# Two attention passes and a recurrent cell on one core: another order of items in the second pass, a last cell rounded in halves, first bias sums on another engine

## The chip, the core and the metric

The kernel runs on one core of a Trainium2 chip. Its engines are TensorE (PE, with weight loads shown as PEld), VectorE (DVE), ScalarE (ACT), GpSimd (POOL) and SyncE (SP, which here only issues DMAs). Each runs its own instructions in order and waits for the others by semaphores. The metric is the device time of one execution in microseconds (us); lower is better. Three runs of the kernel before took 4418.53, 4421.33 and 4421.95 us.

## The reference

Input x is 32 sequences of 512 tokens and 256 channels in float32. The layers come in this order, each on a normalised x and added to x:

```python
x = x + attn_a(norm(x))     # 16 heads of 16, causal; keys and values shared by the heads
x = x + ffn(norm(x))
x = x + attn_b(norm(x))     # 16 heads of 16, causal, full q, k, v
x = x + ffn(norm(x))

def ffn(x):                 # the 32 sequences are the steps of a recurrence over 512 rows
    c = broadcast(in_c)
    for xt in x:
        f = sigmoid(xt @ wf.T + c @ uf.T + bf)
        i = sigmoid(xt @ wi.T + c @ ui.T + bi)
        g = tanh(xt @ wc.T + c @ uc.T + bc)
        c = f * c + i * g
    return tanh(x @ wo.T + c @ uo.T + bo)   # c of the last step only
```

So the output of each ffn needs the cell after all 32 sequences.

## The kernel before, in words

There are two passes, A (attn_a and the first recurrence) and B (the output of the first ffn, attn_b, the second recurrence), and a last stage that makes the output. A pass takes the sequences one a step, in a software pipeline: step b works on sequences b + 2 (loads and normalisation), b + 1 (projections), b (scores) and b - 1 (output of the attention, recurrence). Steps -2 to 1 and 30 to 32 are unrolled, 2 to 29 are one hardware loop; step 32 only finishes sequence 31.

A step has 44 units, 11 for each of four groups of four heads. At each unit `u`, PE computes scores for the exponentials, `e{u}` (L1039), ACT takes the exponentials (`exps`, L676), POOL zeroes the masked triangle (`mask`, L533). All else is in items, and their places are written by hand in TABLES (L93): for each engine, which items follow unit u. An engine runs its items in just that order. The items that matter here:

- `x`: the next of 44 score blocks for the row maxima (PE, L1025); DVE takes the maximum (L811), in two PSUM banks.
- `p{g}.{q}`: probabilities times values of group g, in four parts, p.0 of units 0 to 3 of the group, p.1 of 4 to 7, p.2 of 8 and 9, p.3 of unit 10 (L1052). p waits for POOL's masks.
- `m`, `y`, `yT`, `o`, `sT`, `xT`, `q`, `k`, `v`: transposes and projections. `a{i}` and `g{i}`: the six gate products with the input and with the cell; `h0`, `h1`: x @ wo. All these fill two PSUM banks (ps_w) in turn: an item waits until the item two before it was copied out (`claim`, L973).
- ACT: `g{i}` gate (L689), `n` copy of an attention sum (L685), `s0` rounding of the cell to its high part c_h (L698), `h0`, `h1` copies to h_out, `q+`, `k+` second parts (L646), `t0`, `t1` tanh of the ffn output in pass B.
- DVE: `c0`, `c1` cell sums (L869), `s1` low part c_l of the cell (L880), `po` residual and norm, `lx` norm of the next x, `xT`, `yT` low parts (L805).
- POOL: `b0`, `b1` add the cell's term of the ffn output (c_bias) to h_in, `r0`, `r1` add its tanh to x_in (L577), `q+`, `k+` third parts (L544), `w` moves values.
- SP: `hst` stores h_out, `load`, `hload`, `st`, `wq`, `wk`, `d` move data for the next steps.

After each pass PE multiplies the last cell by uo into two banks (`BIAS`, end of the file) and DVE adds bo, which gives c_bias. Before pass B's first norm, DVE also sets the cell back to in_c (`first_state`, L772). After pass B, SP loads x and h rows for the last stage (from L451 on), in which DVE adds c_bias, ACT takes tanh and POOL adds x.

Of the kernel before, what the change touches and what calls it, by code (L numbers as in the profile page):

```python
# [80 lines left out]
for _items, _off in (("lx0 lx1 lx2 lxr lx3 lx4 xT0 xT1 load hload b0 b1 t0 t1 r0 r1 x2st", 2),  # L81
# [63 lines left out]
def items_of(name, engine, u):  # L145
    return TABLES[name][engine].get(u, "").split()
# [95 lines left out]
def build(nc, x, wts, cols, bo_rows, out):  # L242
    ctx = ExitStack()
    with ctx:
# [271 lines left out]
        def _(pool):  # L516
# [82 lines left out]
            def step(ph, b0, b, w):  # L599
                for u in range(UA):  # L600
                    if happens(f"e{u}", b0):
                        mask(ph, b, u)
                    for use in items_of(ph.name, "POOL", u):
                        if happens(use, b0):
                            item(ph, b, w, use)
# [569 lines left out]
```

## Time and profile before

| | |
|---|---|
| median of three runs | 4421.33 us |
| profiled execution | 4419.06 us |
| its span from first to last instruction | 4417.3 us |
| PE busy | 4122.6 us, 93% of the span |
| DVE, ACT, POOL busy | 3459.9, 2504.5, 1778.3 us |
| granted TensorE clock, mean | 0.965 of full speed |

The span begins with the first instruction and ends with the last; 1.8 us of the execution's own time lie outside it. Pass A ends at some 2070 us of the span, pass B at some 4283 us, and the last stage takes the rest. Busy time of PE is from the modelled ends of pipelined matmuls, so that a row's duration is longer than the time to the next matmul's start.

### The profile page before, as it was taken

The numbers are of one execution on the slowest core, as the hardware profiler recorded it, in microseconds if no ns is written. First come the engines' busy times: TensorE is split into PE (matmuls) and PEld (weight loads), VectorE is DVE, ScalarE is ACT, GpSimd is POOL, SyncE is SP. The second block draws the span as 40 slices with busy tenths as digits, with TensorE's granted clock in tenths as the row PEclk, the third lists the DMA queues.
The fourth block names the chain that finished last, engine by engine and source line by source line (L and its number), as shares of the span: only waits on it lengthen the run. The fifth ranks groups of instructions, "written<-read, shape, count | busy, mean of one in ns | idle before, by whom it ended". The sixth has DMA issues, their size and how long they took to land.

```text
span 4417.3 us, 112536 instructions
## 1 busy us (share of the span) xinstructions
PE 4122.6 (93%) x29072; PEld 2674.5 (61%) x29072; DVE 3459.9 (78%) x11788; ACT 2504.5 (57%) x5027; POOL 1778.3 (40%) x3727
## 2 busy tenths in 40 slices
PE   5999999999999999996899999999999999999960
PEld 2566666666666666655466666666666666666540
DVE  6888888888888888873677878878877877877737
ACT  3566556665566656662455655655665665665532
POOL 3343333333333333331344444444444444444318
PEclk7999999999999999997799999999999999999985
DMA  3222222222222222221444444444444444444329
GB/s 97 78 84 77 79 78 85 84 76 80 77 85 85 76 80 77 86 70 42 124 122 119 120 121 119 120 121 120 122 120 118 120 121 118 119 123 119 86 103 378
DMA packets 357851, 467.07 MB, mean 106 GB/s; under 512 B 54272, under 2 KB 306688, under 8 KB 357760
## 3 DMA queue, kind: packets, MB, share of 16 engines
q1 hardware_dynamic: 357760, 466.02, 36.3%
q8 instruction: 38, 0.62, 0.1%
q14 instruction: 53, 0.43, 0.0%
HBM read 286.00 MB, written 177.73 MB: 105 GB/s over the span
## 4 chain that ended last, share of the span: by engine, by line
PE 84%; issue 6%; ACT 4%; POOL 3%; DVE 2%; DMA 1%; SPq 0%; ACTq 0%; POOLq 0%; DVEq 0%
PE ps_w L969 39%; PE ps_y L1062 14%; PE ps_max L1035 13%; PE ps_exp L1047 11%; PE ps_w L985 6%; ACT probs L682 2%; POOL ks L615 1%; POOL qs L615 1%; PE ps_w L1087 1%; DVE ps_max L820 1%; POOL probs L541 1%; ACT y_raw L687 0%; ACT xT_h L632 0%; PE ps_w L1020 0%; DMA scratch<-parts 0%
## 5 line engine op out<-in xcount | busy, mean ns | idle before, releaser
L820 DVE CUSTOM_DVE_ANT_0 ps_max<-ps_max,neg_mask 128x512 f32<-128x512 f32 (+3 forms) x4096 | 1934.9, 511 | 582.1 <-PE ps_max L1035 570.8
L682 ACT ACTIVATE probs<-ps_exp 128x512 f32<-128x512 f32 (+1 forms) x2816 | 1454.0, 558 | 530.7 <-PE ps_exp L1047 460.7
L541 POOL TENSOR_SCALAR_AFFINE_SELECT probs<-probs 128x128 f32<-128x128 f32 (+2 forms) x2816 | 1009.3, 369 | 1632.7 <-ACT probs L682 1610.3
L1035 PE MATMUL ps_max<-ks,qs 96*128 96x512 bf16 (+3 forms) x4096 | 987.4, 307 | 45.9 <-DVE row_max L820 30.9
L1047 PE MATMUL ps_exp<-qs,ks 98*128 98x512 bf16 (+3 forms) x4096 | 899.1, 302 | 5.7 <-ACT probs L682 2.7
L1062 PE MATMUL ps_y<-probs,v_sb 128*32 128x512 f32 (+3 forms) x8192 | 702.7, 443 | 30.4 <-POOL probs L541 30.0
L1035 PEld LDWEIGHTS ps_max<-ks,qs 96*128 96x128 bf16 x4096 | 330.4, 98 | 568.9 <-DVE row_max L820 288.1
L820 DVE DVE_READ_ACCUMULATOR2_ANT row_max<- 128x1 f32 x4096 | 572.8, 140 | 0.0
L1047 PEld LDWEIGHTS ps_exp<-qs,ks 98*128 98x128 bf16 x4096 | 360.1, 98 | 324.1 <-ACT probs L682 109.9
L694 ACT ACTIVATE gate<-ps_w,col 128x512 f32<-128x512 f32 x384 | 263.3, 686 | 499.6 <-PE ps_w L969 499.6
L549 POOL TENSOR_TENSOR parts<-rest,parts 128x512 bf16<-128x512 f32 x224 | 266.3, 1189 | 322.1 <-ACT parts L649 322.1
L1062 PEld LDWEIGHTS ps_y<-probs,v_sb 128*32 128x32 f32 x8192 | 193.3, 109 | 298.7 <-issue 128.7
L969 PE MATMUL ps_w<-tT_h,wh 128*128 128x512 f32 x768 | 341.2, 444 | 4.6 <-DVE tT_l L808 4.2
L969 PE MATMUL ps_w<-c_h,wh 128*128 128x512 f32 x768 | 341.1, 444 | 0.0
L969 PE MATMUL ps_w<-wh,tT_h 128*128 128x256 f32 x1024 | 310.5, 303 | 4.5 <-DVE tT_l L808 3.2
L969 PE MATMUL ps_w<-tT_l,wh 128*128 128x512 f32 x768 | 304.7, 397 | 0.0
L969 PE MATMUL ps_w<-c_l,wh 128*128 128x512 f32 x768 | 304.1, 396 | 0.0
L969 PE MATMUL ps_w<-tT_h,wl 128*128 128x512 f32 x768 | 303.5, 395 | 0.0
L969 PE MATMUL ps_w<-c_h,wl 128*128 128x512 f32 x768 | 303.0, 394 | 0.0
L969 PE MATMUL ps_w<-wl,tT_h 128*128 128x256 f32 x1024 | 286.4, 280 | 0.0
L969 PE MATMUL ps_w<-wh,tT_l 128*128 128x256 f32 x1024 | 285.9, 279 | 0.0
L643 ACT ACTIVATE parts<-ps_w 128x512 bf16<-128x512 f32 x224 | 133.4, 596 | 247.3 <-PE ps_w L969 231.5
(111 smaller groups left out, 6562.1 us busy)
## 6 DMA issues: line engine op xcount, KB each, us to landing
scratch<-parts SPq DMA_DIRECT2D x576, 128.0 KB
qs<-scratch SPq DMA_DIRECT2D x256, 192.0 KB, 3.0
qs<-scratch SPq DMA_DIRECT2D x256, 128.0 KB, 3.1
x_dram<-x_new SPq DMA_DIRECT2D x64, 512.0 KB, 3.7
ks<-scratch SPq DMA_DIRECT2D x128, 192.0 KB, 3.5
x_in<-x SPq DMA_DIRECT2D x32, 512.0 KB, 3.8
qs<-scratch SPq DMA_DIRECT2D x256, 64.0 KB, 3.0
x_res<-x SPq DMA_DIRECT2D x32, 512.0 KB, 3.9
```

Of the source, the lines that this page charges most:

```text
L541: pool.affine_select(out=pr, in_=pr, compare_op=ALU.is_ge, fill=0.0, base=0, pattern=[[0, k], [1, P]], channel_multiplier=-1).then_inc(S[" ...
L549: pool.tensor_tensor(part[:, 2 if unit % 2 == 0 else 0, :], rest[:, at % 2, :], part[:, 1, :], ALU.subtract).then_inc(S["part3"], 1)
L615: pool.tensor_tensor(x_c[i], x_c[i], h_c[i], ALU.add).then_inc(sum_c, 1)
L643: act.activation(parts[:, at % 2, 0 if unit % 2 == 0 else 2, :], ps_w[:, w.slot(use), :], ACT.Copy, scale=SCALE if unit % 2 == 0 else 1.0) ...
L682: act.activation(probs[:, P_AT[u], 0:used], ps_exp[:, E_AT[u], 0:used], ACT.Exp)\
L694: act.activation(gate[:, g, m, :], ps_w[:, w.slot(use), :], ACT.Tanh, bias=col[:, 2 * g + m:2 * g + m + 1], scale=0.5 if g < 2 else 1.0)\
L820: ins = dve.tensor_tensor_reduce(out=bank, in0=bank, in1=neg_mask[:, T - width:T], scale=1.0, scalar=LOWEST, op0=ALU.add, op1=ALU.max, acc ...
L969: ins = pe.matmul(dst, a, b, start=first and i == 0, stop=last and i == n - 1)
L985: ins = pe.transpose(bank[:, b * P:(b + 1) * P], src[:, b, k * P:(k + 1) * P], ident[:, :])
L1035: ins = pe.matmul(bank, qs[0:ROWS, 4 * g + j, qb * P:(qb + 1) * P], ks[0:ROWS, 4 * g if ph.shared else 4 * g + j, 0:width], start=True, st ...
L1047: ins = pe.matmul(ps_exp[:, E_AT[u], i * width:(i + 1) * width], ks[0:ROWS + 2, 4 * g if ph.shared else 4 * g + j, kb * P:(kb + 1) * P], q ...
L1062: ins = pe.matmul(ps_y[32 * j:32 * j + 32, T - width:T], v_sb[:, kb, g, v:v + 32], probs[:, P_AT[g * NU + unit], i * width:(i + 1) * width ...
```

## The change

1. TABLES: pass B's places are all new on the five engines; in pass A, PE's `x`, `y3`, `g3` move by a unit at three places. The other engines of A stay.
2. In step 32 of each pass (`b == NB`), PE and ACT run `h0` and `h1` behind all else.
3. In step 32, the cell is rounded in two halves: ACT makes the high part of half 0 right behind gate g5 and that of half 1 at `s0`; DVE makes the low parts in two instructions. The products of the last cell with uo are split: both banks' terms of half 0 first, then those of half 1.
4. In pass B's steps -2 and -1, POOL's `b0`, `b1`, `r0`, `r1` go to DVE, behind unit 16, and `first_state(1)` is moved from between the passes to step -1, ahead of them.

```diff
     "B": {
-        "ACT": {2: "n3 q0 k0", 3: "yT0", 4: "q0+ yT1", 6: "m1", 8: "k0+", 9: "q1", 11: "v0 k1 sT0 m2 sT1",
...
+        "ACT": {0: "q0", 1: "n3 m1", 2: "q0+", 3: "k0 yT0", 5: "yT1 k0+ v0", 6: "q1", 8: "q1+ v1 k1",
...
+EARLY = (-2, -1)
...
+LAST_THERE = ("h0", "h1")
+def items_of(name, engine, u, b):
+    items = TABLES[name][engine].get(u, "").split()
+    if b == NB and engine in ("PE", "ACT"):
+        items = [item for item in items if item not in LAST_THERE]
+        if u == UA - 1:
+            items += LAST_THERE
+    return items
...
-                        if happens(use, b0):
+                        if happens(use, b0) and not (b0 in EARLY and use in ("b0", "b1", "r0", "r1")):
                             item(ph, b, w, use)
...
+            def half_state_high(ph, n, m):
+                wait(act, ph, "c_sum", n, 3 * m + 3)
+                act.activation(c_h[:, m, :], cell[:, m, :], ACT.Copy)\
+                    .then_inc(half_high if m == 0 else S["c_new"], 1)
...
+                    if not ph.shared and b0 in EARLY and u == UA // 2 - 6:
+                        if b0 == EARLY[-1]:
+                            first_state(1)
+                        for i in range(2):
+                            add_bias(ph, b + OFF["b0"], i)
+                        for i in range(2):
+                            add_output(ph, b + OFF["r0"], i)
...
-                if ph.shared:
-                    first_state(1)
...
+                banks = [claim(w, use) for use in BIAS]
+                pe.wait_ge(half_low, 1 if ph.shared else 2)
+                for i in range(len(BIAS)):
+                    bias_part(banks[i], i, 0, by_rows=not ph.shared)
                 wait(pe, ph, "c_low", NB - 1, 1)
                 for i, use in enumerate(BIAS):
-                    filled(by_token(claim(w, use), i, c_h, c_l, U_O, by_rows=not ph.shared), w, use)
+                    filled(bias_part(banks[i], i, 1, by_rows=not ph.shared), w, use)
```

What moves in the order of the instructions is shown at three places. REGISTER_ALU and ISA rows prepare waits. The first is ACT in pass B's loop, before, units 33 to 36, where the cell is rounded (c_h); m_part is the item m0:

```order
L673 ACTIVATE m_part<-ps_w 16x128
L339 ISA
L701 ACTIVATE c_h<-cell 128x1024
L339 REGISTER_ALU
L682 ACTIVATE probs<-ps_exp 128x512
L339 REGISTER_ALU
L682 ACTIVATE probs<-ps_exp 128x512
L339 REGISTER_ALU
L682 ACTIVATE probs<-ps_exp 128x512
```

The same rounding on ACT in the changed loop, units 39 to 41; h_out is item h1, xT_h is xT1:

```order
L697 ACTIVATE probs<-ps_exp 128x384
L755 ACTIVATE h_out<-ps_w 128x512
L354 ISA
L716 ACTIVATE c_h<-cell 128x1024
L354 REGISTER_ALU x2
L697 ACTIVATE probs<-ps_exp 128x384
L357 REGISTER_ALU
L647 ACTIVATE xT_h<-ps_w 128x512
```

The rounding stood ahead of the exponentials of units 34 to 36, which p3.0 needs; now it stands ahead of that of unit 40, which p3.1 needs.

The second place is ACT early in the loop of B, before; parts from ps_w are q0 and k0, tT_h is yT0, parts from rest is q0+:

```order
L643 ACTIVATE parts<-ps_w 128x512
L342 REGISTER_ALU
L643 ACTIVATE parts<-ps_w 128x512
L339 REGISTER_ALU
L682 ACTIVATE probs<-ps_exp 128x512
L632 ACTIVATE tT_h<-ps_w 128x512
L339 REGISTER_ALU x2
L682 ACTIVATE probs<-ps_exp 128x384
L649 ACTIVATE parts<-rest 128x512
```

The same stretch of ACT after; parts from ps_w is k0 alone, the two tT_h are yT0 and yT1, and the 384 wide rows are units 4 and 5:

```order
L658 ACTIVATE parts<-ps_w 128x512
L357 REGISTER_ALU
L647 ACTIVATE tT_h<-ps_w 128x512
L354 REGISTER_ALU x2
L697 ACTIVATE probs<-ps_exp 128x384
L354 REGISTER_ALU
L697 ACTIVATE probs<-ps_exp 128x384
L647 ACTIVATE tT_h<-ps_w 128x512
```

Now yT0 comes ahead of unit 4's exponential, and units 4 and 5 come ahead of yT1.

The third place is DVE between the passes and in B's steps -2 and -1, before; c_bias is the sum with bo, the four L838 rows are the splits of q0, k0, q1, k1:

```order
L948 TENSOR_TENSOR c_bias<-ps_w,c_bias 128x512 x2
L775 MEMSET cell 128x1024
L778 TENSOR_SCALAR cell<-cell,col 128x512 x2
L781 CAST c_h<-cell 128x1024
L783 TENSOR_TENSOR c_l<-cell,c_h 128x1024
L788 BN_STATS stats<-x_in 128x6 x4
L796 BN_AGGR mean_var<-stats 128x2 x4
L802 TENSOR_SCALAR xn<-x_in,mean_var,rstd 128x256 x4
L808 TENSOR_TENSOR xT_l<-ps_w,xT_h 128x512 x2
L838 SCALAR_TENSOR_TENSOR rest<-ps_w,parts 128x512 x4
L820 ISA ps_max,row_max<-ps_max,neg_mask 128x512
```

DVE in the same stretch after; the h_in and x_in rows are the sums that POOL made:

```order
L989 TENSOR_TENSOR h_in<-h_in,c_bias 128x512 x2
L996 TENSOR_TENSOR x_in<-x_in,h_in 128x512 x2
L813 BN_STATS stats<-x_in 128x6 x4
L821 BN_AGGR mean_var<-stats 128x2 x4
L827 TENSOR_SCALAR xn<-x_in,mean_var,rstd 128x256 x4
L833 TENSOR_TENSOR xT_l<-ps_w,xT_h 128x512 x2
L863 SCALAR_TENSOR_TENSOR rest<-ps_w,parts 128x512 x4
L800 MEMSET cell 128x1024
L803 TENSOR_SCALAR cell<-cell,col 128x512 x2
L806 CAST c_h<-cell 128x1024
L808 TENSOR_TENSOR c_l<-cell,c_h 128x1024
```

The cell's first state moved from ahead of the first norm to behind the four splits, and the sums stand where it was and again behind it, ahead of the first maximum.

## Rows read from the trace of the kernel before

**Rows 1.** Busy times in ten steps of pass B's loop, instruction counts in brackets.

```profile
2600.00:3260.30 660.30, 652.13 (x4683) 433.09 (x4682) 528.79 (x1832) 392.70 (x790) 294.15 (x601) 1.00 0.43 120
```

**Rows 2.** Chain that ended last, one step of B: start, length, what.

```profile
3027.87 1.41 PE ps_w L969 x12
...
3029.46 0.22 PE ps_exp L1047
...
3035.99 1.00 PE ps_y L1062 x8
...
3038.30 0.44 PE ps_w L985 x4
...
3104.33 0.44 PE ps_w L985 x4
```

**Rows 3.** Timeline late in a step: start, length, engine, instruction, in brackets idle before.

```profile
3040.76 1.04 ACT L701 ACTIVATE c_h<-cell 128x1024 fp32r<-128x1024 f32 x1
...
3042.40 0.29 POOL L541 TENSOR_SCALAR_AFFINE_SELECT probs<-probs 128x128 f32<-128x128 f32 x1 [1.28 <-ACT probs L682]
...
3042.77 1.22 DVE L883 TENSOR_TENSOR c_l<-cell,c_h 128x1024 fp32r<-128x1024 f32 x1
3042.88 1.26 POOL L541 TENSOR_SCALAR_AFFINE_SELECT probs<-probs 128x128 f32<-128x128 f32 x1 [0.18 <-ACT probs L682]
...
3043.85 0.33 PE L1035 MATMUL ps_max<-ks,qs 96*128 96x384 bf16 x1
...
3043.98 0.57 ACT L734 ACTIVATE h_out<-ps_w 128x512 f32<-128x512 f32 x1
...
3044.46 0.57 ACT L632 ACTIVATE xT_h<-ps_w 128x512 fp32r<-128x512 f32 x1
...
3044.88 1.06 PE L1062 MATMUL ps_y<-probs,v_sb 128*32 128x512 f32 x8 [0.71 <-POOL probs L541]
3044.94 0.84 ACT L682 ACTIVATE probs<-ps_exp 128x384 f32<-128x384 f32 x2
```

**Rows 4.** Timeline early in a step, PE at units 5 and 6.

```profile
3055.76 0.60 PE L985 MATMUL ps_w<-ident,tok 128*128 128x128 f32 x4
...
3056.42 0.34 PE L1035 MATMUL ps_max<-ks,qs 96*128 96x384 bf16 x1
...
3056.60 0.33 PE L1047 MATMUL ps_exp<-qs,ks 98*128 98x384 bf16 x1
...
3056.97 0.66 PE L985 MATMUL ps_w<-ident,tok 128*128 128x128 f32 x4
...
3057.55 1.07 PE L1062 MATMUL ps_y<-probs,v_sb 128*32 128x512 f32 x8
```

**Rows 5.** Timeline between the passes, from the cell's first state to the first norm.

```profile
2071.32 0.91 DVE L775 MEMSET cell<- 128x1024 f32 x1 [0.35 <-DVE c_bias L948]
...
2072.30 2.67 POOL L591 TENSOR_TENSOR h_in<-h_in,c_bias 128x512 f32<-128x512 f32 x2 [37.98 <-DMA h_in<-ha_dram]
2073.60 0.63 ACT L729 ACTIVATE h_in<-h_in 128x512 f32<-128x512 f32 x1 [9.32 <-POOL h_in L591]
...
2079.05 1.39 DVE L788 BATCH_NORM_STATS2 stats<-x_in 128x6 f32<-128x256 f32 x4
```

**Rows 6.** Timeline of DVE in pass A, first and last instruction of its first state.

```profile
120.44 0.91 DVE L775 MEMSET cell<- 128x1024 f32 x1
...
123.07 1.23 DVE L783 TENSOR_TENSOR c_l<-cell,c_h 128x1024 fp32r<-128x1024 f32 x1
```

**Rows 7.** Timeline of DVE in pass B's step -1.

```profile
2104.55 0.69 DVE L838 SCALAR_TENSOR_TENSOR rest<-ps_w,parts 128x512 f32<-128x512 f32 x1 [3.71 <-ACT parts L643]
2109.75 0.70 DVE L820 CUSTOM_DVE_ANT_0 ps_max<-ps_max,neg_mask 128x512 f32<-128x512 f32 x1 [4.51 <-PE ps_max L1035]
```

**Rows 8.** Timeline of pass B's end and the start of the last stage.

```profile
4276.62 0.37 SPq L429 DMA_DIRECT2D hb_dram<-h_out  x1
...
4300.59 5.82 DVE L956 TENSOR_TENSOR probs<-probs,c_bias 128x1024 f32<-128x1024 f32 x3 [16.44 <-DMA probs<-hb_dram]
```

More of the change, by code:

```diff
@@ L111 @@
     "B": {
[16 rows of a table removed]
[16 rows of a table added]
+               41: "hst"},
     },
@@ L160 @@
         for _u in range(UA):
-            for _item in items_of(_ph, "PE", _u):
+            for _item in items_of(_ph, "PE", _u, _b):
                 if _item in BANKED and happens(_item, _b):
@@ L438, in step @@
                 for u in range(UA):
-                    for use in items_of(ph.name, "SP", u):
+                    for use in items_of(ph.name, "SP", u, b0):
                         if happens(use, b0):
@@ L602, in step @@
                         mask(ph, b, u)
-                    for use in items_of(ph.name, "POOL", u):
-                        if happens(use, b0):
+                    for use in items_of(ph.name, "POOL", u, b0):
+                        if happens(use, b0) and not (b0 in EARLY and use in ("b0", "b1", "r0", "r1")):
                             item(ph, b, w, use)
@@ L740, in step @@
                         exps(ph, b, u)
-                    for use in items_of(ph.name, "ACT", u):
-                        if happens(use, b0):
+                    for use in items_of(ph.name, "ACT", u, b0):
+                        if use == "s0" and b0 == NB:
+                            half_state_high(ph, b + OFF[use], 1)
+                        elif happens(use, b0):
                             item(ph, b, w, use)
+                        if use == "g5" and b0 == NB:
+                            half_state_high(ph, b + OFF[use], 0)
             steps(act, pass_a, step)
@@ L884, in state_low, with half_state_low @@
                     .then_inc(S["c_low"], 1)
+            def half_state_low(ph, n, m):
+                if m == 0:
+                    dve.wait_ge(half_high, 1 if ph.shared else 2)
+                else:
+                    wait(dve, ph, "c_new", n, 1)
+                dve.tensor_tensor(c_l[:, m, :], cell[:, m, :], c_h[:, m, :].bitcast(F32), ALU.subtract)\
+                    .then_inc(half_low if m == 0 else S["c_low"], 1)
             def item(ph, b, w, use):
@@ L927, in step @@
                         take_max(ph, b + OFF[f"x{v}"], v)
-                    for use in items_of(ph.name, "DVE", u):
-                        if happens(use, b0):
+                    for use in items_of(ph.name, "DVE", u, b0):
+                        if use == "s1" and b0 == NB:
+                            for m in range(KC):
+                                half_state_low(ph, b + OFF[use], m)
+                        elif happens(use, b0):
                             item(ph, b, w, use)
@@ L939, in step, with add_bias, add_output @@
                             dve.wait_ge(S["c_low"], 1)
+            def add_bias(ph, n, i):
+                half = h_in[:, 2 * i:2 * i + 2, :]
+                wait(dve, ph, "hb_loaded", n, 16)
+                dve.tensor_tensor(half, half, c_bias[:, 2 * i:2 * i + 2, :], ALU.add).then_inc(S["hb_sum"], 1)
+            def add_output(ph, n, i):
+                half = x_in[:, 2 * i:2 * i + 2, :]
+                wait(dve, ph, "x_loaded", n, 16)
+                wait(dve, ph, "h_tanh", n, i + 1)
+                dve.tensor_tensor(half, half, h_in[:, 2 * i:2 * i + 2, :], ALU.add).then_inc(S["x2_sum"], 1)
             for ph in (pass_a, pass_b):
@@ L986, in turn, with by_token, bias_part @@
                 return ins
-            def by_token(bank, i, hi, lo, tile, by_rows=False):
+            def by_token(bank, i, hi, lo, tile):
+                for b in range(2):
+                    at = 2 * i + b
+                    blk = slice(at * P, at * P + P)
+                    ins = exact(bank[:, b * C:(b + 1) * C],
+                                [(hi[:, k, blk], lo[:, k, blk], wh[:, 512 * tile + k * C:512 * tile + (k + 1) * C],
+                                  wl[:, 512 * tile + k * C:512 * tile + (k + 1) * C]) for k in range(KC)])
+                return ins
+            def bias_part(bank, i, k, by_rows):
+                cut = slice(512 * U_O + k * C, 512 * U_O + (k + 1) * C)
                 for b in range(2):
@@ L994, in by_token @@
                     ins = exact(bank[:, b * C:(b + 1) * C],
-                                [(hi[:, k, blk], lo[:, k, blk], wh[:, 512 * tile + k * C:512 * tile + (k + 1) * C],
-                                  wl[:, 512 * tile + k * C:512 * tile + (k + 1) * C]) for k in range(KC)])
+                                [(c_h[:, k, blk], c_l[:, k, blk], wh[:, cut], wl[:, cut])], k + b == 0, k + b == KC)
                 return ins
@@ L1121, in step @@
                         scores_exp(ph, b, u)
-                    for use in items_of(ph.name, "PE", u):
+                    for use in items_of(ph.name, "PE", u, b0):
                         if use == "x":
```

3 lines of the change are left out of this document (1 added, 2 removed), and 42 rows, old and new, of the table TABLES.

## The prediction

> **What bounds the kernel now.** I read the busy times by stretch first, then the chain of waits over one step, then the timeline at each place where PE stands still. In ten steps of pass B's loop PE is busy for 652.1 of 660.3 us, at the full clock (the granted clock reads 1.00, the 2.4 GHz level) [rows 1]. So a step is PE's own work plus a small sum of waits. The chain of waits repeats itself: the same four transposes stand in it at 3038.30 and at 3104.33, so a step of B is 66.03 us [rows 2]. No PE work is added or dropped in a step; only waits can go or come.
>
> The waits of a step I take from start times, because the ends of matmuls are modelled. Late in the step, p3.0 starts at 3044.88, 1.03 us after the maximum block ahead of it at 3043.85 [rows 3]. A block of that width takes 0.18 us where nothing stops PE (3056.42 to 3056.60) [rows 4]. So p3.0 waits 0.85 us, for POOL's mask. The reader should see why: ACT rounds the cell (1.04 us) ahead of three exponentials that p3.0 needs, and one mask takes 1.26 us instead of 0.29 [rows 3].
>
> Early in the step there are three smaller ones [rows 4]: the block at 3056.42 starts 0.66 us after four transposes began, which take 0.44 [rows 2], so 0.22; the next transposes start 0.37 us after a block of 0.18, so 0.19; and p0.0 starts 0.58 us after four transposes, so 0.14. Together 0.55. A step of B has 0.85 + 0.55 = 1.40 us that another order could remove, and that is the upper bound of its gain.
>
> **Part 1, the order of pass B.** Of the waits before, p3.0's should go: it moves from unit 39 to 41 and the rounding moves behind the exponentials that it needs. The three early ones go too, as the items around them are all placed anew. What is late next? I follow three chains through the new order, with costs on PE of 0.22 us for a unit's block of 512, 256 or 128 columns, 0.18 for 384, 0.44 for four transposes, 1.00 for a p.0 [rows 2, 4]; on ACT, copies of 512 columns follow each other by 0.48 (3043.98, 3044.46, 3044.94), two exponentials of 384 columns take 0.84, so 0.42 each, and the rounding takes 1.04 [rows 3].
>
> First, p3.1. ACT takes unit 39's exponential when its scores are there (0.33, the length of such a block), 0.42, then h1's copy 0.48, the rounding 1.04. DVE's low part follows (1.22), beside which a mask of POOL that started 0.11 us later took 1.26 us: it ended 0.15 us after that low part. Unit 40's mask lands in the same place, so I end it 0.29 us after DVE: 0.33 + 0.42 + 0.48 + 1.04 + 1.22 + 0.29 and 0.10 for hand-overs is 3.88 us from e39 [rows 3]. PE has e39, e40, x18 (0.18 each), e41, x19, p3.0 (1.00), xT1 and y2 (0.44 each), e42, x20, e43 before p3.1: 0.54 + 5 x 0.22 + 1.00 + 0.88 = 3.52. Wait: 0.36.
>
> Rows 3 show that the mask was held; the Trainium skill has the reason, "SBUF — State Buffer", section "Who interferes with whom": a DVE instruction with two inputs in SBUF and a GpSimd instruction that reads SBUF share a port, and whichever issues second is blocked until the first ends. The trace agrees (1.26 against 0.29 us). By that rule this wait exists; without it the mask would follow its own exponential, PE would not wait at p3.1, and the sum below would be 10 us lower.
>
> Second, e7 needs unit 4's exponential, which on ACT now stands behind yT0's copy. From yT0's start: transposes 0.60 [rows 4], copy 0.48, exponential 0.42, hand-overs 0.10: 1.60. PE has yT0, x27, e6, yT1: 0.44 + 0.18 + 0.18 + 0.44 = 1.24. Wait: 0.36.
>
> Third, o0 needs DVE's low part of yT1, whose copy on ACT stands behind units 4 and 5. From the end of unit 4's exponential: unit 5's 0.42, the copy 0.57, the low part 0.61 (half of c_l's 1.22), hand-overs 0.10: 1.70. PE from e7 on: 0.18, x28 0.18, p0.0 1.00, x29 0.18, with 0.05 ahead of e7: 1.59. Wait: 0.11.
>
> New waits 0.36 + 0.36 + 0.11 = 0.83, old ones 1.40. I followed only the chains that looked tight, and each of the others may cost a little, so I add 0.15 for them. Net -0.42 us a step. It counts in the 28 steps of the loop and in step 1, whose groups are all there: 29 x -0.42 = -12.2 us. Bounds: all old waits go and none comes, 29 x -1.40 = -40.6 us; or each of the three chains is one ACT copy (0.48) longer, 29 x (0.98 + 1.44 - 1.40) = +29.6 us. I stay by the chains that I could follow.
>
> **Part 2, pass A's moves.** Three PE items change places with a unit's block, other engines keep their order: 0, with 29 x 0.18 = 5 us to either side if one block of 384 columns were now waited for.
>
> **Part 3, step 32 and the halves.** h0's twelve products, 1.41 us [rows 2], leave the path to the last gates, so the gates are 1.4 us earlier; at the old end of the chain h1's copy stood behind the whole rounding, now h0's and h1's copies stand behind half of it, which is even (-0.5 + 0.5). What ends the wait at pass B's end is not the cell: DVE starts the last stage at 4300.59 after 16.44 us of waiting for h rows, which SP loads only after the store of h_out at 4276.62 [rows 8]. That store goes out 1.4 us earlier: -1.4 us, 0 to -1.4. The split products themselves are worth 0, as they are done before those rows land; were that cover gone, they would save about a microsecond.
>
> **Part 4, between the passes.** Before, DVE takes from 2071.32 to 2079.05 for the cell's first state and starts the norm then [rows 5]; the same alone takes from 120.44 to 124.30 [rows 6], so 3.86 us instead of 7.73 beside POOL's sums. Now POOL's first sum at 2072.30 becomes DVE's, 1.4 us earlier by part 3. Four sums of 0.61 with tanh 0.63 [rows 5] between: the first halves to 2072.1, tanh to 2072.2 and 2072.8, the second halves to 2073.4, so the norm starts at 2073.6: -5.4 us. POOL's two sums in step -1 stood between the third parts of q0 and k0, about 2.7 us [rows 5], so the chain of q and k up to the last split at 2104.55 [rows 7] is 5.4 to 8.1 us earlier, at 2096.5 to 2099.2. Behind it DVE now has the first state and sums: 0.69 + 3.86 + 2 x 0.61 + tanh 0.63 + one part copy 0.6 + 0.61 + hand-overs 0.2 = 7.8 us if POOL leaves it alone, 11.7 if not. So the first maximum moves from 2109.75 [rows 7] to between 2104.3 and 2110.9. I take -4.0 us, nearer the end without POOL, since only POOL's two third parts of q1 and k1 fall there; bounds -5.4 and +1.1. What steps 0 and 1 of B then do in the new order no row shows; I take 0, with 5 us to either side. In those steps the q and k transfers are the cover; if they end the waits anyway, this part gives nothing.
>
> **Sum.** Against the profiled execution's own 4419.06 us (2.3 us below the median of the runs): -12.2 - 1.4 - 4.0 = -17.6, so 4401.5 us.
>
> **The rivals.** *The mask gets the port first.* If DVE is later by half a microsecond at the low part, the mask of unit 40 goes ahead and p3.1 does not wait: net -0.78 a step, 29 x -0.78 - 5.4 = -28.0, so 4391. For it: DVE has the maxima x18 and x19 right before. Against: these end before the rounding does.
>
> *The wait only moves.* ACT's row of n2, m0, h0, xT0, h1 and the rounding is as long as it was, and what p3.0 loses p3.1, e0 and q0 find again: new waits of 1.40, net 0, only parts 3 and 4: 4413.7. For it: PE has only three banks of scores and two for items, so each late exponential is felt within three units. Against: the sums above.
>
> *Slower: the six products in a row.* At units 7 and 8 PE now runs o0, o1, v0, q1, v1, k1 with almost no scores between. k1 needs q1's bank: ACT's part 0.57, DVE's remainder 0.69 [rows 7] and hand-overs 0.15 are 1.41 us; PE has e8, x32, x33, v1 between, 0.22 x 3 + 1.41 = 2.07. Margin 0.66. In that time DVE also has two residual sums, their statistics and four maxima. From the point where DVE is more than 0.66 us behind there, k1 waits, and sT1 for k1; if DVE is behind by one maximum, one sum and one remainder (0.70 + 0.61 + 0.69 = 2.0 us), both waits come to 1.3 + 0.7: +2.0 - 0.42 = +1.6 a step, 29 x 1.6 - 5.4 = +41, so 4460; at half of that 4428. For it: DVE is the second busiest, 528.8 of 660.3 us [rows 1]. Against: a sixth of its time is free.
>
> *It does not do what it says.* If the store of h_out is not earlier and first_state lies beside POOL, parts 3 and 4 give +1.1 and the loop alone counts: 4408.
>
> **How the numbers follow.** My forecast 0.42, the mask first 0.20, the wait moves (with the last rival) 0.20, slower 0.18. A difference of 0.2% (8.8 us) is about what a measurement of this kernel can tell from no change. The forecast's own range is 4390 to 4412 (0.35 us a step is 10 us); three quarters of it are faster by more than that. Faster 0.31 + 0.20 + 0.09 = 0.60; same 0.11 + 0.09 + 0.03 = 0.23; slower 0.02 + 0.15 = 0.17. The range 4381 to 4430 reaches past the mask-first case and to half of the slower one.
>
> **What would show it.** In the profile after: a step of B of about 65.6 us; p3.0 without idle time ahead of it; a mask of 1 us or more beside DVE's low part, and idle time before p3.1; PE waiting for ACT before e7; first norm at about 2073.6 us; last stage 1.4 us after its usual distance to pass B's end. I am wrong if the step is longer than 66.2, or if waits stand at units 7 to 10, at the products in a row.

## The result, and the profile after

The changed kernel takes 4380.79 us (median of 4 runs, 4379.18 to 4383.57), the kernel before 4421.64 (4 runs, 4418.53 to 4422.43). The ratio is 0.991 with an interval of 0.9892 to 0.9927: 40.9 us or 0.9% faster. I had forecast 4401.5 with a range from 4381 to 4430. The direction was right, the gain is twice the forecast, and the time lies 0.2 us below the range.

The profiled executions are 4419.06 and 4381.79 us long, with spans of 4417.3 and 4380.1. I cut both spans at the same events: the start of unit 0's exponential in a step (ACT, L682 before, L697 after), the end of the last cell of a pass, the start of the first norm behind it. Half clock is the time at the 1.2 GHz level, 2 x (1 - granted clock) of the stretch.

| stretch | before, us (half clock) | after, us (half clock) | change | forecast |
|---|---|---|---|---|
| start and pass A up to step 31 | 1961.1 (58) | 1960.8 (58) | -0.3 | 0 |
| A's steps 31, 32, to the last cell | 101.6 (20.5) | 96.5 (10.2) | -5.1 | -1.4 |
| last cell to first norm | 16.4 (11.0) | 12.4 (2.9) | -3.9 | -4.0 |
| first norm to B's first exponential | 50.7 (40.5) | 52.4 (45.5) | +1.6 | +1.4 |
| B's step 0 | 61.2 (27.0) | 54.2 (9.6) | -7.0 | 0 |
| B's steps 1 to 30 | 1980.4 (0) | 1962.5 (0) | -17.9 | -12.2 |
| B's steps 31, 32, to the last cell | 103.7 (17.1) | 99.6 (20.5) | -4.1 | -1.4 |
| last cell to the end | 142.3 | 141.7 | -0.6 | 0 |
| span | 4417.3 | 4380.1 | -37.2 | -17.6 |

So the loop gave half as much again as forecast, and some 16 us more came from three stretches outside it (the last steps of either pass and step 0 of B), for which I had 2.8.

**The loop.** Ten steps of pass B after, busy times as in [rows 1] (length; busy time of PE, PEld, DVE, ACT and POOL; granted clock, DMA share, GB/s):

```profile
2568.86:3223.19 654.33, 652.09 (x4681) 436.45 (x4680) 531.87 (x1831) 400.98 (x790) 297.17 (x601) 1.00 0.44 121
```

PE's work in the loop is the same 652.1 us, but the ten steps last 654.3 instead of 660.3: 65.43 us a step, 0.60 less. PE's idle time fell from 8.2 to 2.2 us. The timeline late in a step (start, length, engine, instruction, in brackets the idle time before) answers to [rows 3]:

```profile
3087.13 0.50 PE L1112 MATMUL ps_exp<-qs,ks 98*128 98x384 bf16 x2
...
3087.85 0.38 PE L1100 MATMUL ps_max<-ks,qs 96*128 96x256 bf16 x2
...
3088.16 1.06 PE L1127 MATMUL ps_y<-probs,v_sb 128*32 128x512 f32 x8
...
3088.37 1.06 ACT L716 ACTIVATE c_h<-cell 128x1024 fp32r<-128x1024 f32 x1
...
3089.46 1.23 DVE L908 TENSOR_TENSOR c_l<-cell,c_h 128x1024 fp32r<-128x1024 f32 x1
...
3090.00 0.84 POOL L556 TENSOR_SCALAR_AFFINE_SELECT probs<-probs 128x128 f32<-128x128 f32 x1 [1.58 <-ACT probs L697]
...
3090.53 0.39 PE L1112 MATMUL ps_exp<-qs,ks 98*128 98x128 bf16 x4
...
3090.89 0.85 PE L1127 MATMUL ps_y<-probs,v_sb 128*32 128x384 f32 x8
```

p3.0 (3088.16) has no idle time ahead of it any more: it starts 0.31 us after the blocks of 256 columns ahead of it (3087.85), which need 0.22. The mask of unit 40 now lies beside DVE's low part: it takes 0.84 us and ends at 3090.84, 0.15 us after the low part, the same distance as in [rows 3]. p3.1 starts 0.36 us after the scores ahead of it (3090.53). Those need 0.22, but the rest is not all a wait: the same two rows are 0.32 us apart where the mask is done long before (the kernel with only the rounding moved, below). So p3.1 waits 0.04. Early in the step, against [rows 4]:

```profile
3032.65 0.60 ACT L658 ACTIVATE parts<-ps_w 128x512 bf16<-128x512 f32 x1 [0.89 <-PE ps_w L1024]
...
3032.96 0.60 PE L1040 MATMUL ps_w<-ident,tok 128*128 128x128 f32 x4
...
3033.28 0.69 DVE L863 SCALAR_TENSOR_TENSOR rest<-ps_w,parts 128x512 f32<-128x512 f32 x1 [0.55 <-ACT parts L658]
...
3034.09 0.87 ACT L697 ACTIVATE probs<-ps_exp 128x384 f32<-128x384 f32 x2
3034.11 0.63 PE L1040 MATMUL ps_w<-ident,tok 128*128 128x128 f32 x4 [0.22 <-DVE rest L863]
...
3034.63 0.34 PE L1112 MATMUL ps_exp<-qs,ks 98*128 98x384 bf16 x1
3034.80 0.33 PE L1100 MATMUL ps_max<-ks,qs 96*128 96x384 bf16 x1
...
3035.07 1.06 PE L1127 MATMUL ps_y<-probs,v_sb 128*32 128x512 f32 x8
```

One wait that counts is left here: yT1 (3034.11) starts 0.38 us later than its place in PE's row, when DVE's remainder of k0 (3033.28 + 0.69) has freed the bank. e7 (3034.63) comes when unit 4's exponential, at 3034.09, is done, but by then yT1 has already cost the time. p0.0 (3035.07) starts 0.27 us after a block of 384 columns with no idle time ahead of it, where the next block would start after 0.18: such a p comes 0.09 later without waiting for anything.

**Between the passes**, against [rows 5, 7]:

```profile
2069.79 1.40 DVE L813 BATCH_NORM_STATS2 stats<-x_in 128x6 f32<-128x256 f32 x4
...
2094.05 0.69 DVE L863 SCALAR_TENSOR_TENSOR rest<-ps_w,parts 128x512 f32<-128x512 f32 x1 [3.58 <-ACT parts L658]
2094.90 0.91 DVE L800 MEMSET cell<- 128x1024 f32 x1 [0.16 <-issue]
...
2097.99 1.03 PE L1100 MATMUL ps_max<-ks,qs 96*128 96x512 bf16 x2 [4.67 <-DMA ks<-scratch]
...
2098.63 1.29 DVE L989 TENSOR_TENSOR h_in<-h_in,c_bias 128x512 f32<-128x512 f32 x2
...
2102.26 0.69 DVE L845 CUSTOM_DVE_ANT_0 ps_max<-ps_max,neg_mask 128x512 f32<-128x512 f32 x1
```

The first norm is 9.3 us earlier than before, the first maximum (2102.26) only 7.5: PE starts on its scores at 2098.0, and DVE comes to them 4.3 us later, after the first state and the sums.

**Step 0 of pass B**, before and then after, the same view as the first row:

```profile
2129.76:2190.97 61.21, 52.73 (x314) 25.95 (x313) 40.76 (x158) 30.92 (x66) 26.45 (x58) 0.78 0.39 106
```

```profile
2122.14:2176.38 54.24, 47.18 (x314) 23.37 (x314) 39.77 (x157) 31.42 (x65) 26.45 (x58) 0.91 0.47 128
```

The same 314 matmul records keep PE busy for 5.6 us less, at a granted clock of 0.91 instead of 0.78, and PE's idle time falls from 8.5 to 7.1 us. PE's waits for DVE's maxima in this step, before and then after (us in total, times, longest):

```profile
PE ps_max L1035 <- DVE row_max L820: 7.1, 10, 1.9
```

```profile
PE ps_max L1100 <- DVE row_max L845: 4.1, 11, 0.6
```

**The end**, against [rows 8]: h_out's last store and the last stage's first sum.

```profile
4240.13 0.37 SPq L444 DMA_DIRECT2D hb_dram<-h_out  x1
...
4263.56 9.10 DVE L1011 TENSOR_TENSOR probs<-probs,c_bias 128x1024 f32<-128x1024 f32 x4 [16.14 <-DMA probs<-hb_dram]
```

DVE still waits some 16 us for the rows; the last stage follows the store by 23.4 us (before 24.0).

### The profile page after: what moved, and what is told of

The parts are those of the page before. It is cut to its first block, busy times and chain, and to the rows that moved or that the text cites. A ratio compares the mean times of both kernels' runs of the same rounds, so it can differ in the third digit from the quotient of the medians.

```text
span 4380.1 us, 112663 instructions
## 1 busy us (share of the span) xinstructions
PE 4110.2 (94%) x29072; PEld 2678.3 (61%) x29072; DVE 3468.8 (79%) x11798; ACT 2530.1 (58%) x5029; POOL 1773.8 (40%) x3719
## 4 chain that ended last, share of the span: by engine, by line
PE 86%; issue 5%; ACT 3%; DVE 2%; POOL 2%; DMA 1%; SPq 0%; ACTq 0%; POOLq 0%; DVEq 0%
PE ps_w L1024 40%; PE ps_y L1127 14%; PE ps_max L1100 13%; PE ps_exp L1112 12%; PE ps_w L1040 6%; ACT probs L697 1%; POOL ks L630 1%; POOL qs L630 1%; PE ps_w L1152 1%; DVE ps_max L845 1%; DVE rest L863 1%; ACT parts L658 0%; ACT y_raw L702 0%; PE ps_w L1085 0%; ACT xT_h L647 0%
## 5 line engine op out<-in xcount | busy, mean ns | idle before, releaser
L697 ACT ACTIVATE probs<-ps_exp 128x512 f32<-128x512 f32 (+1 forms) x2816 | 1457.4, 558 | 414.3 <-PE ps_exp L1112 303.4
L1100 PE MATMUL ps_max<-ks,qs 96*128 96x512 bf16 (+3 forms) x4096 | 975.9, 305 | 48.4 <-DVE row_max L845 33.2
L1112 PE MATMUL ps_exp<-qs,ks 98*128 98x512 bf16 (+3 forms) x4096 | 943.6, 303 | 7.8 <-ACT probs L697 4.5
L1100 PEld LDWEIGHTS ps_max<-ks,qs 96*128 96x128 bf16 x4096 | 348.4, 98 | 453.4 <-DVE row_max L845 212.1
L1112 PEld LDWEIGHTS ps_exp<-qs,ks 98*128 98x128 bf16 x4096 | 349.8, 98 | 383.2 <-ACT probs L697 142.1
L845 DVE DVE_READ_ACCUMULATOR2_ANT row_max<- 128x1 f32 x4096 | 582.0, 142 | 0.0
L1024 PE MATMUL ps_w<-c_h,wh 128*128 128x512 f32 x768 | 351.4, 458 | 0.0
```

The source lines that it names most:

```text
L697: act.activation(probs[:, P_AT[u], 0:used], ps_exp[:, E_AT[u], 0:used], ACT.Exp)\
L845: ins = dve.tensor_tensor_reduce(out=bank, in0=bank, in1=neg_mask[:, T - width:T], scale=1.0, scalar=LOWEST, op0=ALU.add, op1=ALU.max, acc ...
L1024: ins = pe.matmul(dst, a, b, start=first and i == 0, stop=last and i == n - 1)
L1100: ins = pe.matmul(bank, qs[0:ROWS, 4 * g + j, qb * P:(qb + 1) * P], ks[0:ROWS, 4 * g if ph.shared else 4 * g + j, 0:width], start=True, st ...
L1112: ins = pe.matmul(ps_exp[:, E_AT[u], i * width:(i + 1) * width], ks[0:ROWS + 2, 4 * g if ph.shared else 4 * g + j, kb * P:(kb + 1) * P], q ...
```

## The experiments

Times are medians against the kernel before on the same chip (its medians there were 4418.2 to 4420.1 us).

**Each part alone, in the kernel before.** First the order of pass B:

```
     "B": {
-        "PE": {1: "x", 2: "p3.2 p3.3 x", 4: "x y3 q0 x k0 x x", 5: "yT0 x", ...
+        "PE": {0: "q0 x", 1: "p3.2 p3.3 x m1", 2: "x", 3: "y3 x k0", ...
```

> The kernel before with the new table of pass B alone. Theory 1: the new order does the loop's gain (17.9 us over steps 1 to 30), and, as it spaces sT0 further from o1, the 2.7 us of step 31, and also fills PE in step 0 so that the half clock lasts some 10 us there instead of 27 (7.0 us): together -27.6, so 4394 us. Rival: step 0 only gains because pass B starts earlier by the sums on DVE; then -20.6, 4401 us, with step 0 still at about 61 us.

Measured: 4382.38 us, ratio 0.9914 (0.9900 to 0.9927): -37.7 us. Step 0 took 53.7 us with 9.0 of half clock, steps 31 and 32 to the last cell 98.8, steps 2 to 29 1829.5. The order alone does nearly all of the gain, and step 0's part of it needs no earlier start of pass B. The rival falls. It even gave 10 us more than theory 1's sum; in the profile 2.6 of these are steps 1 to 30, 2.2 the last two steps and 2.8 the stretch from the first norm to the first exponential (47.9 us instead of 50.7); the rest is the distance of the median from the profiled execution (4384.10). So the new order also shortens the way to the first exponential: from the last cell it is 64.1 us here, with POOL's sums, and 64.8 in the changed kernel, with DVE's.

Then the sums and the first state:

```
+                    if not ph.shared and b0 in EARLY and u == UA // 2 - 6:
+                        if b0 == EARLY[-1]:
+                            first_state(1)
...
-                if ph.shared:
-                    first_state(1)
```

> The kernel before with only the sums of steps -2 and -1 on DVE and the cell's first state moved behind them. Theory 1: 3.9 us less from the last cell to the first norm, 1.6 us given back before the first exponential, step 0 stays at 61 us: -2.3, so 4419 us. Rival: step 0 goes to 54 us with it, as the granted clock rises earlier: -9.3, so 4412 us.

Measured: 4419.38 us, ratio 1.0000 (0.9991 to 1.0009). Last cell to first norm 12.3 us (-4.1), first norm to first exponential 53.4 (+2.6), step 0 58.8 with 17.9 us of half clock. What is won ahead of the norm is mostly given back behind it, and step 0 stays long. It is 2.4 us shorter than in the profile of before, which is no gain of this part: step 0 in the old order took 58.8 to 63.8 us in five profiles, with 17.9 to 32.4 us of half clock.

The halves:

```
+                        if use == "s0" and b0 == NB:
+                            half_state_high(ph, b + OFF[use], 1)
...
+LAST_THERE = ("h0", "h1")
```

> The kernel before with only the last step's h0 and h1 behind the gates and the last cell rounded by halves. Theory 1: 1.4 us at each pass's end and 0.5 us behind pass B: -3.3, so 4418 us; step 32 of pass A keeps its two stretches of half clock. Rival: the whole 5.1 us of pass A's last steps come from this part: -7, so 4414 us.

Measured: 4417.06 us, ratio 0.9993 (0.9984 to 1.0002). The interval holds 1, so the time alone decides nothing. Pass A's last steps took 96.7 us with 10.2 of half clock, as if the rival were right. One profile is not enough for that, as the table over all profiles shows (below).

Pass A's order:

```
-               ... 4: "x", 5: "y3 q0 x", ...
+               ... 3: "x", 4: "y3", 5: "q0 x", ...
```

> The kernel before with the new table of pass A alone. Theory 1: 1.1 us less before the loop, 0.03 us more in each of 28 steps, and in steps 31 and 32 one stretch of half clock of about 10 us goes (3.7 us): -4, so 4417 us. Rival: the clock of step 32 has nothing to do with the order: 0 to -0.3, so 4421 us.

Measured: 4417.31 us, ratio 0.9992 (0.9983 to 1.0001): no difference that can be told. The loop step was 61.20 us here, 61.25 before, 61.33 in the kernel with B's order alone, which has the old order of pass A: these hundredths are the execution, not the order. A's last steps took 100.3 us with 17.1 of half clock, so the stretch of half clock that theory 1 wanted gone is there, although the time came out near its 4417. The rival's account of the clock is not contradicted: the profiles of the table have long and short half clock with the old order of pass A, and with the new one.

A's steps 31 and 32 over the profiles, ordered by the half clock in them:

| half clock, us | h0 ahead of the gates, us | h0 behind them, us |
|---|---|---|
| 20.5 | 101.6, 101.7 | 99.8, 100.1 |
| 17.1 | 99.9, 100.2, 100.3 | 99.0 |
| 10.2 | 97.9 | 96.0 to 96.7 (six) |
| 6.8 | | 96.1 |

At the same half clock, moving h0 is worth 0.9 to 1.9 us, as forecast. How much half clock falls into this stretch differs from one execution to the next in either kind of kernel. The profile of before had caught a long one, that of after a short one: 3.7 of the 5.1 us are half clock. Whether moving h0 also makes the short one more frequent is open: 17 us or more of it stand in five of the six profiles with h0 ahead and in three of the ten with h0 behind, and the means are 100.3 and 97.3 us.

**Where outside the loop the order acts.** Two kernels with the old order in some steps of pass B alone (there -2, -1, 0; then NB - 1, NB):

```
+    table = "B_old" if name == "B" and b in (-2, -1, 0) else name
-    items = TABLES[name][engine].get(u, "").split()
+    items = TABLES[table][engine].get(u, "").split()
```

> The changed kernel with the old order of pass B in its steps -2, -1 and 0 alone; all other steps as changed. Theory 1: step 0's 7 us belong to the order of these steps (3 to 4 us of waits for maxima, the rest half clock that lasts longer when PE stands still): step 0 back at 57 to 62 us, loop unchanged at 65.4, in all 4384 to 4388 us. Rival: step 0 is short because the clock or the start ahead of it is better in the changed kernel: step 0 stays at 53 to 55 us, 4381 us.

Measured: 4384.87 us, ratio 0.9924 (0.9910 to 0.9937): 33.3 us less than the kernel before, where the changed kernel had 40.9. Step 0 is back at 60.1 us, the loop stays at 65.37:

```profile
2123.06:2183.20 60.14, 50.34 (x313) 25.51 (x312) 40.60 (x158) 30.93 (x66) 26.52 (x58) 0.84 0.38 106
```

> The changed kernel with the old order of pass B in its steps 31 and 32 alone. Theory 1: the 4.8 us from step 31's first exponential to the last cell belong to the order there (sT0's 3.6 us of waiting for the norm comes back): 104 to 105.5 us instead of 99 to 100, in all 4385 to 4387 us. Rival: they come from the state in which the loop leaves the engines: 99 to 100 us, 4381 us.

Measured: 4382.75 us, ratio 0.9916 (0.9903 to 0.9930). The stretch to the last cell is back at 104.6 us. Against the kernel before, the median is 35.4 us shorter, where that of the changed kernel was 40.9 shorter; the difference of 5.5 fits, but it is less than the spread of these runs (4376.25 to 4387.20), so that the reading rests on the profile. PE's waits in 60 us from step 31's first exponential (us in total, times, longest), in the kernel before, in this one and in the changed one:

```profile
PE ps_w L985 <- DVE tok L802: 3.6, 1, 3.6
PE ps_max L1035 <- DVE row_max L820: 1.8, 3, 1.2
```

```profile
PE ps_w L1059 <- DVE tok L846: 3.6, 1, 3.6
PE ps_max L1119 <- DVE row_max L864: 1.8, 3, 1.2
```

```profile
PE ps_max L1100 <- DVE row_max L845: 2.9, 4, 1.7
...
PE ps_w L1040 <- DVE tok L876: 0.2, 1, 0.2
```

In the old order sT0 stands 3.6 us for the norm of the tokens: the q1, v0 and k1 between o1 and it belong to the next batch and do not exist in step 31. In the new order sT0 stands further back and waits for nothing that the profile shows (the 0.2 is the wait of a yT).

Step 0's 7 us have two halves, which a kernel with the old order and a busier PE takes apart:

```
+            def keep_busy(times, width):
+                for _ in range(times):
+                    pe.matmul(ps_exp[:, 0, 0:width], wh[:, 0:P], wh[:, 0:width], start=True, stop=True)
...
+                                if not ph.shared and b0 == -1 and v == UA // 2:
+                                    keep_busy(8, 512)
                                 scores_max(ph, b + OFF[f"x{v}"], v)
+                                if not ph.shared and b0 == -1:
+                                    keep_busy(1, 256)
```

> The kernel before with idle products for PE in step -1 of pass B, in places where it waits: eight of 512 columns ahead of the first maximum and one of 256 columns behind each of the 22 maxima (into a bank of scores that nobody uses there; they change no result). Theory 1, step 0 is 6 to 7 us shorter in the new order because the granted clock is at half for 9 us of it instead of 27: with PE busier ahead of step 0 the half clock ends earlier, step 0 falls from 61 to about 55 us, in the row of the granted clock no more than 10 us of it at half: 4415 us. Rival, the new order takes waits out of step 0: step 0 stays at 59 to 62 us whatever the clock does ahead of it, and the idle products cost 0 to 3 us: 4420 to 4423 us.

Measured: 4415.54 us, ratio 0.9990 (0.9980 to 0.9999). Step 0:

```profile
2125.60:2183.08 57.48, 47.06 (x314) 24.14 (x313) 40.19 (x158) 30.78 (x66) 26.36 (x58) 0.91 0.40 111
```

The clock is that of the new order (0.91), and so are PE's 47.1 us of work; the step is 3.7 us shorter than before and still 3.2 longer than in the new order, since PE now stands idle for 10.4 us, 3.4 more than there. Its waits for the maxima grew:

```profile
PE ps_max L1039 <- DVE row_max L820: 9.0, 13, 2.3
```

Each theory was half right: of the 7.0 us between the two profiles about 3.7 are clock, about 3.2 waits that the new order takes away. The split is rough, since step 0 in the old order took 58.8 to 63.8 us over the profiles without idle products; the 57.5 us lie below all of them, and above the 53.1 to 54.4 of the new order in seven profiles.

**The waits of the loop.** Only the rounding moved, in the kernel before:

```
-   "ACT": ... 33: "m0 s0", 36: "n2", 37: "h1 xT0", 42: "xT1"
+   "ACT": ... 33: "m0", 36: "n2", 37: "h1 xT0", 40: "s0", 42: "xT1"
-   "DVE": ... 38: "lx4 s1", 40: "xT0", 42: "y2 xT1"
+   "DVE": ... 38: "lx4", 40: "xT0", 41: "s1", 42: "y2 xT1"
```

> The kernel before with only the cell's rounding (and its low part on DVE) moved, from unit 33 to behind unit 40's exponential, and the low part to unit 41. Theory 1, the wait of p3.0 (0.87 us) is the rounding in front of its exponential and the low part beside its mask: p3.0 waits no more, unit 40's mask now falls beside the low part and p3.1 waits 0.1 to 0.4 us: step 65.3 to 65.6 us, 28 steps and 4400 to 4408 us. Rival, the wait only moves to p3.1: step 65.9 to 66.2, 4418 to 4424 us.

Measured: 4436.55 us, ratio 1.0037 (1.0023 to 1.0052): slower than either theory, a step of 66.57 us. (The rounding stands one exponential later here than in the changed kernel, where it is ahead of unit 40's.) p3.0's wait is gone, and p3.1 has none, its mask (3054.82, 0.29 us) being done long before it:

```profile
3055.46 0.39 PE L1047 MATMUL ps_exp<-qs,ks 98*128 98x128 bf16 x4
3055.78 0.85 PE L1062 MATMUL ps_y<-probs,v_sb 128*32 128x384 f32 x8
```

PE stands at two other places instead, at the next step's unit 0 and at its second maximum:

```profile
2991.01 0.39 PE L1047 MATMUL ps_exp<-qs,ks 98*128 98x512 bf16 x1 [0.39 <-ACT probs L682]
2993.28 0.39 PE L1035 MATMUL ps_max<-ks,qs 96*128 96x512 bf16 x1 [0.66 <-DVE row_max L820]
```

ACT's exponentials of the step's end now stand behind the rounding, and DVE's maxima behind the low part. So moving the rounding by itself, at least to this place, is no gain; it needs the neighbours placed anew with it.

Then yT0's copy in the changed kernel:

```
-   "ACT": ... 3: "k0 yT0", 5: "yT1 k0+ v0"
+   "ACT": ... 3: "k0", 4: "yT0", 5: "yT1 k0+ v0"
```

> The changed kernel with yT0's copy on ACT behind unit 4's exponential instead of ahead of it; PE's order as it is. Theory 1, yT1's 0.38 us wait is for the bank that k0's remainder on DVE frees, and e7's wait, which I had counted, does not show because yT1 stands in front of it: nothing changes, step 65.4 us, 4381 us. Rival, the wait is for the exponential: 0.3 us a step less, 4372 us.

Measured: 4376.88 us, ratio 0.9908 (0.9891 to 0.9924). The time lies between the two forecasts, and the step decides: it is 65.34 us, within what one order shows in different executions (65.34 to 65.43), and yT1 still starts 0.38 us late. Theory 1 holds: the exponential is not what holds yT1.

The same, with yT1 behind unit 7's scores:

```
-   "PE": ... 6: "yT1", 7: "x p0.0 x o0 ...
+   "PE": ... 7: "x yT1 p0.0 x o0 ...
```

> The same, and yT1 on PE behind unit 7's scores and the next maximum instead of ahead of them. Theory 1, PE has work of 0.36 us ready while k0's remainder ends, so yT1 does not wait; o0, which needs yT1's low part, then waits 0.1 to 0.2 us in its place: step 65.15 to 65.25 us, 4374 us. Rival, o0 waits for all of it, as yT1 comes no earlier: step 65.4, 4381 us.

Measured: 4394.77 us, ratio 0.9943 (0.9926 to 0.9960): a step of 65.97 us, worse than both. The maximum that I put ahead of yT1 has its own wait, and o0 pays again:

```profile
2978.64 0.34 PE L1099 MATMUL ps_max<-ks,qs 96*128 96x384 bf16 x1 [0.50 <-DVE row_max L844]
...
2980.92 0.35 PE L1023 MATMUL ps_w<-wh,tT_h 128*128 128x256 f32 x1 [0.24 <-DVE tT_l L832]
```

And k0 one block earlier:

```
-   "PE": ... 3: "y3 x k0", 4: "x", ...
+   "PE": ... 3: "y3 k0 x", 4: "x", ...
```

> The changed kernel with k0's products on PE one maximum's block earlier (unit 3: y3, k0, x25). Theory 1: yT1's 0.38 us wait is k0's bank, held by ACT's part and DVE's remainder; with k0 0.2 us earlier the wait is 0.2 us: step 65.2 us, 28 steps -5 us, 4375 us. Rival: DVE's queue holds it, since x25's maximum stands ahead of the remainder there and comes 1.4 us later: wait 0.4 us or more, step 65.4 to 65.8, 4381 to 4392 us.

Measured: 4383.42 us, ratio 0.9918 (0.9901 to 0.9934), a step of 65.60 us. Time and step are the rival's: x25's maximum, now late, stands ahead of k0's remainder in DVE's queue. yT1's own wait did become shorter, 0.29 us, but k0 starts 0.14 later behind its transposes, and the block behind yT0 waits 0.19 for its maximum.

```profile
2968.29 0.70 DVE L845 CUSTOM_DVE_ANT_0 ps_max<-ps_max,neg_mask 128x512 f32<-128x512 f32 x1 [0.90 <-PE ps_max L1100]
2968.91 0.14 DVE L845 DVE_READ_ACCUMULATOR2_ANT row_max<- 128x1 f32 x1
2968.91 0.69 DVE L863 SCALAR_TENSOR_TENSOR rest<-ps_w,parts 128x512 f32<-128x512 f32 x1
```

At units 3 to 7 several waits end within a few tenths of each other; what is taken from one shows at the next.

**What the change left lying.** The first state moved into DVE's idle time, in the changed kernel:

```
+                    if not ph.shared and b0 == EARLY[-1] and u == 8:
+                        first_state(1)
                     if not ph.shared and b0 in EARLY and u == UA // 2 - 6:
-                        if b0 == EARLY[-1]:
-                            first_state(1)
```

> The changed kernel with the cell's first state (3.9 us of DVE) moved in step -1 of pass B from behind k1's remainder to ahead of q1's, where DVE stands idle for 4.6 us. Theory 1: between the last cell and the first exponential the sums on DVE gain 3.9 us up to the first norm, but the first state then stands between k1's remainder and the first maximum and gives most of that back; moved into the gap, the first maximum starts 3 to 3.8 us earlier and so does the first exponential: norm to first exponential 52.4 to about 49 us, 4377 us. Rival: the first maximum is held by the transfer of ks (PE's first product ran 4.3 us before the maximum) or by the sums behind the state, so nothing moves: 52 us, 4381 us.

Measured: 4371.90 us, ratio 0.9890 (0.9874 to 0.9907). First norm to first exponential is 48.8 us instead of 52.4, and DVE now waits for PE's scores, not PE for DVE:

```profile
2091.61 0.69 DVE L863 SCALAR_TENSOR_TENSOR rest<-ps_w,parts 128x512 f32<-128x512 f32 x1 [3.40 <-ACT parts L658]
2092.22 1.28 DVE L989 TENSOR_TENSOR h_in<-h_in,c_bias 128x512 f32<-128x512 f32 x2
...
2096.45 0.70 DVE L845 CUSTOM_DVE_ANT_0 ps_max<-ps_max,neg_mask 128x512 f32<-128x512 f32 x1 [0.53 <-PE ps_max L1100]
```

So the first state was what the change gave back behind the norm. Idle products in the changed kernel:

```
+                    if not ph.shared and isinstance(n, int) and n == 0 and use == "xT0":
+                        keep_busy(24, 512)
...
+                                if not ph.shared and b0 == -1 and v == UA // 2:
+                                    keep_busy(8, 512)
                                 scores_max(ph, b + OFF[f"x{v}"], v)
+                                if not ph.shared and b0 == -1:
+                                    keep_busy(1, 256)
```

> The changed kernel with idle products of PE in pass B's steps -2 and -1: 24 of 512 columns while PE waits for the first norm, eight ahead of the first maximum and one of 256 columns behind each maximum of step -1 (into a bank of scores unused there; no result changes). Theory 1, the stretch from the norm to the first exponential holds 45 us of half clock, and its products (some 10 us of them in the chain) would be done in half the time: half clock under 25 us there, -4 us, 4377 us. Rival: the stretch is held by DVE, ACT and transfers and the granted clock matters only in step 0, which has 9.6 us of half clock left: 0 to -2 us, or the idle products delay the chain: +1 to +5 us.

Measured: 4376.17 us, ratio 0.9905 (0.9888 to 0.9921). The half clock between norm and first exponential fell from 45.5 to 31.4 us, and the stretch by 1.9 (50.5 us); step 0 took 52.9 with 6.8 of half clock. The time is theory 1's, but against the kernel before it is 42.2 us less, only 1.3 more than the changed kernel had. The rival is nearer: 14 us more of full clock were worth 1.9 us there, for the stretch is mostly held by other engines and transfers. Both together:

```
+                    if not ph.shared and b0 == EARLY[-1] and u == 8:
+                        first_state(1)
...
+                        keep_busy(24, 512)
```

> The changed kernel with the first state in DVE's idle time ahead of q1's remainder and PE's idle products in steps -2 and -1 of pass B, together. Theory 1: the two touch different waits (DVE's queue ahead of the first maximum; PE's clock in the products behind it and in step 0), so they add up: norm to first exponential about 47 us, step 0 about 53 us, 4368 us. Rival: with the first maximum earlier, the idle products stand in its way or the clock's share is gone already: 4371 us or more, as with the first state alone.

Measured: 4368.31 us (4364.79 to 4370.57), ratio 0.9880 (0.9864 to 0.9897), the fastest of the study, 51 us under the kernel before. Step 0 took 52.4 us, first norm to first exponential 48.3, hardly less than with the first state alone (48.8): the two add up in step 0, not ahead of it.

## Why the prediction was right and where it failed

**What held.** PE's own work in the loop is unchanged and waits alone moved. p3.0's wait went. The rounding's low part now holds unit 40's mask. By the Trainium skill, "SBUF — State Buffer", section "Who interferes with whom", a DVE instruction with two inputs in SBUF blocks a later GpSimd read; the trace agrees here too (0.84 us beside the low part, 0.29 alone). Pass A's moves were worth nothing that can be told, and moving h0 0.9 to 1.9 us where I had 1.4. The six products in a row cost nothing: PE shows no wait at k1 or sT0. The mask did not go ahead of the low part, and the wait did not merely move.

**Part 4 came out by luck.** From the last cell to the first exponential the two profiles differ by -2.3 us, where I had -2.6. But the sums on DVE gave -1.5 in the old order, and nothing on top of the new one: 64.1 us with the order alone, 64.0 to 65.3 in five kernels that have both (67.1 before). The order, for which I had no term there, shortened the way; the sums gained 3.9 us ahead of the norm, and the first state behind k1's remainder took them back.

**The step that failed** is the one on what lies around the loop: "What steps 0 and 1 of B then do in the new order no row shows; I take 0, with 5 us to either side", and the order's gain "counts in the 28 steps of the loop and in step 1". Steps 31 and 32 did not enter the sum for the order at all. Measured, step 0 gave 7.0 us, and the last two steps about 5.9: 104.4 us on average in the seven profiles with the old order there, 98.6 in the nine with the new one (the move of h0 counts in this, but the 104.6 below are measured with h0 behind). With the old order put back, 60.1 us come back in step 0 (by steps -2 to 0 together; which of them is not shown) and 104.6 in the last two. Rows for both places lay in the trace before: PE's 8.5 us of idle time and a clock of 0.78 in step 0, and a wait of 3.6 us for the norm in step 31. I had asked only what was late in a full step. In step 31 the cover is missing, because the next batch's products do not exist there, and the order shows its bare distance; a full step hides it.

**The loop** was mis-sized in both of its terms: -0.42 a step forecast, -0.60 in the profile, -0.65 on average (steps 2 to 29 took 1848.1 to 1849.0 us in profiles of the old order, 1829.4 to 1832.1 of the new). The old waits of 1.40 were some 1.2: a p starts 0.27 us behind a block of 384 columns when nothing stops it, not 0.18, so that p3.0 waited 0.76, and p0.0 starts 0.58 us after its transposes where p0.2 of the same step, with no wait, starts 0.56 after its own (3068.77 to 3069.33). So the new waits are not 0.98 but some 0.6. p3.1 waits 0.04, not 0.36, although its mask is held: from e39 to the mask's end it is 3.71 us (I had 3.88, with the mask 0.29 behind the low part, where my own row had 0.15), and PE's row in between takes 3.72 (I had 3.52, without what p3.0 and p3.1 add by starting later). The 0.36 at e7 stands at yT1 instead, as 0.38 for k0's bank, which I had not followed; both end at the same time, so they count once. Of my signs two did not show: a mask of 1 us or more, and PE waiting for ACT ahead of e7.

Two figures of the rivals do not follow from their terms, without a part in the forecast: half of the 2.0 us of waits at the products in a row gives some 4430 us, not 4428, and DVE is free for a fifth of its time, not a sixth.

**The clock**: 3.7 us at pass A's end are half clock, which none of my terms had; that they belong to the execution and not to the change is likely, as the kernel before with idle products, whose pass A is the same, showed 10.2 us of it, but not shown. Taken together: 17.6 forecast, 5.7 more in steps 1 to 30, 7.0 in step 0, 2.7 in the last two, 3.7 at A's end, and 0.6 in small things behind the last cell make 37.3 of the 37.2 us of the spans.

## What to carry to other kernels

Before pricing an order written for a loop, walk it also through the first and the last steps, where some items do not exist: list PE's waits there, and count them apart. A distance between two starts is a wait only by as much as it exceeds that of the same two kinds of rows where nothing is late. Where several engines' queues end within tenths of a microsecond at one place, moving one item hands the wait to its neighbour; price the move by the next queue that is late, not by the wait that it removes. Work with a free place should go where its engine waits (the first state: 3.6 us), not merely behind the thing that was critical.

## What I had not expected of the hardware

A's steps 31 and 32 showed 6.8 to 20.5 us at the 1.2 GHz level in nine kernels whose pass A is the same, and took 96.0 to 100.1 us; the kernel before ranged from 4414.3 to 4425.8 us over 27 runs. So two profiles can differ by 4 us in a stretch that no edit touched. A granted clock is also worth less than its ratio where other engines are close behind: in step 0 with the old order, 17 us less of half clock made PE's work 5.7 us shorter and the step 3.7. Idle products while PE waits did raise it: after 30 of them, step 0's granted clock was 0.91, against 0.75 to 0.85 in five profiles of the same order without them.
